# Attention: one key tile of a block's first step is exponentiated by GpSimd as a power of e

### What does this kernel compute?

```python
scores = jnp.einsum('bhqd,bhkd->bhqk', q, k)
scores = scores + bias            # by bucket of the distance k - q, one table per head
attn = jax.nn.softmax(scores.astype(jnp.float32), axis=-1).astype(scores.dtype)
out = jnp.einsum('bhqk,bhkd->bhqd', attn, v)
```

### What does the change do?

In blocks whose first step has three tiles and no band, VectorE copies the third tile's scores from PSUM to `px`, adding the far constant where it is a left step, GpSimd raises e to that power into `pe`, ScalarE takes two tiles of that step in place of three, and TensorE weighs `pe` as the last matmul of the block. `px` and `pe` have one buffer each. The condition holds in four of the five blocks of a head (not in the second, whose first step has two tiles). The core of the diff:

```diff
@@ -1254,6 +1254,9 @@
 
         vx = [ph.sb(f"vx{i}", [128, NKT * 128], BF16) for i in range(2)]
         far = ph.sb("far", [128, H], F32)
+
+        euler = ph.sb("euler", [128, 1], F32)
+        px, pe = ph.sb("px", [128, QW], F32), ph.sb("pe", [128, QW], BF16)
         klo, khi, qlo, qhi, bld = (ph.sems("klo", 2), ph.sems("khi", 2), ph.sems("qlo", 2),
                                    ph.sems("qhi", 2), ph.sems("bld", 2))
         fard, stripd, scd, bscd = (ph.sem("fard"), ph.sem("stripd"), ph.sem("scd"),
@@ -1261,6 +1264,7 @@
         bandd, expd, avd, rrd, aod = (ph.sem("bandd"), ph.sem("expd"), ph.sem("avd"),
                                       ph.sem("rrd"), ph.sem("aod"))
         vxd, vonesd = ph.sem("vxd"), ph.sem("vonesd")
+        pxd, ped, eud = ph.sem("pxd"), ph.sem("ped"), ph.sem("eud")
 
         def classes(q0, qw):
 
@@ -1283,6 +1287,13 @@
 
         seq = [(h, j, t) for h in range(H) for j in range(NB) for t in range(len(plans[j]))]
         NT = len(seq)
+
+        pooled = {}
+        for h in range(H):
+            for j in range(NB):
+                tiles, has_band, _ = plans[j][0]
+                if len(tiles) == 3 and not has_band:
+                    pooled[(h, j)] = len(pooled)
         bands = [0]
         ends = {}
         starts = {}
@@ -1339,7 +1350,17 @@
                 ready_strip(0)
                 for n, (h, j, t) in enumerate(seq):
                     q0, qw = QB[j]
-                    tiles, has_band, _ = plans[j][t]
+                    tiles, has_band, is_left = plans[j][t]
+                    if t == 0 and (h, j) in pooled:
+                        k = pooled[(h, j)]
+                        vector.wait_ge(scd.h, scd.at(n + 1))
+                        if k:
+                            vector.wait_ge(ped.h, ped.at(k))
+                        elif is_left:
+                            vector.wait_ge(fard.h, fard.at(1))
+                        vector.tensor_scalar(px[:, 0:qw], sc[n % 2][:, 1024:1024 + qw],
+                                             far[:, h:h + 1] if is_left else 0.0, None, AL.add
+                                             ).then_inc(pxd.h, pxd.up())
                     if t == 2 and (h or j):
                         normalize(*((h, j - 1) if j else (h - 1, NB - 1)))
                     if t == 3 and j == NB - 1 and h + 1 < H:
@@ -1368,6 +1389,9 @@
                             tensor.wait_ge(ld[s].h, ld[s].at(16 * (h // 2 + 1)))
                     if n >= 2:
                         tensor.wait_ge(expd.h, expd.at(n - 1))
+                        ph_, pj, pt = seq[n - 2]
+                        if pt == 0 and (ph_, pj) in pooled:
+                            tensor.wait_ge(pxd.h, pxd.at(pooled[(ph_, pj)] + 1))
                     for i, kt in enumerate(tiles):
                         p = 64 * (i % 2)
                         ins = tensor.matmul(sc[n % 2][:, 512 * i:512 * i + qw],
@@ -1388,12 +1412,22 @@
                         tensor.wait_ge(vxd.h, vxd.at(h + 1))
                     if t == 0 and b >= 2:
                         tensor.wait_ge(aod.h, aod.at(b - 1))
+                    with_pe = (h, j) in pooled
+                    if t == 0 and with_pe:
+                        tiles = tiles[0:2]
+                    last = n == ends[(h, j)]
                     for i, kt in enumerate(tiles):
                         ins = tensor.matmul(av[b % 2][:, 0:qw],
                                             vx[h % 2][:, 128 * kt:128 * (kt + 1)],
                                             et[n % 3][:, QW * i:QW * i + qw],
                                             start=(t == 0 and i == 0),
-                                            stop=(n == ends[(h, j)] and i == len(tiles) - 1))
+                                            stop=(last and not with_pe and i == len(tiles) - 1))
+                    if last and with_pe:
+                        kt = plans[j][0][0][2]
+                        tensor.wait_ge(ped.h, ped.at(pooled[(h, j)] + 1))
+                        ins = tensor.matmul(av[b % 2][:, 0:qw],
+                                            vx[h % 2][:, 128 * kt:128 * (kt + 1)],
+                                            pe[:, 0:qw], start=False, stop=True)
                     ins.then_inc(avd.h, avd.up())
 
                 scores(0)
@@ -1409,7 +1443,7 @@
                 for n, (h, j, t) in enumerate(seq):
                     qw = QB[j][1]
                     tiles, has_band, is_left = plans[j][t]
-                    k = len(tiles)
+                    k = 2 if t == 0 and (h, j) in pooled else len(tiles)
                     scalar.wait_ge(scd.h, scd.at(n + 1))
                     if n >= 3:
                         scalar.wait_ge(avd.h, avd.at(n - 2))
@@ -1436,7 +1470,21 @@
                     gpsimd.memset(o[:, :, 64 - 64 * i:128 - 64 * i], 1.0
                                   ).then_inc(vonesd.h, vonesd.up())
                 gpsimd.wait_ge(vonesd.h, vonesd.n)
+                gpsimd.memset(euler[:, :], math.e).then_inc(eud.h, eud.up())
+                gpsimd.wait_ge(eud.h, eud.n)
                 v = self.V[:, :].rearrange("p (k c) -> p k c", c=D)
+
+                def powers(h, j):
+
+                    qw = QB[j][1]
+                    k = pooled[(h, j)]
+                    gpsimd.wait_ge(pxd.h, pxd.at(k + 1))
+                    if k:
+                        ph_, pj = [b for b in pooled][k - 1]
+                        gpsimd.wait_ge(avd.h, avd.at(ends[(ph_, pj)] + 1))
+                    gpsimd.tensor_tensor(pe[:, 0:qw], euler[:, 0:1].broadcast_to([128, qw]),
+                                         px[:, 0:qw], AL.pow).then_inc(ped.h, ped.up())
+
                 for h in range(H):
                     s = h % 2
                     if h >= 2:
@@ -1445,6 +1493,13 @@
                     gpsimd.tensor_copy(o[:, :, 64 * s:64 * s + 64],
                                        v[:, :, 64 * h:64 * (h + 1)]
                                        ).then_inc(vxd.h, vxd.up())
+                    if h:
+                        for j in range(NB):
+                            if (h - 1, j) in pooled:
+                                powers(h - 1, j)
+                for j in range(NB):
+                    if (H - 1, j) in pooled:
+                        powers(H - 1, j)
 
 
     def p4_wo(self, ph):
```

### Where does the old version spend its time?

One profiled execution on the slowest core, in us unless ns is written; L12 is line 12 of the kernel. 1 busy time (PEld: TensorE's weight loads), 2 busy tenths in 40 slices (PEclk: granted clock), 3 DMA queues, 4 the chain that ended last, 5 costly groups with the idle time before them and its releaser, 6 DMA issues. The chain is left out here.

```text
span 3318.2 us, 53684 instructions; the slowest of 8 cores (3305.2 to 3318.2 us)
## 1 busy us (share of the span) xinstructions
PE 2852.7 (86%) x14456; PEld 1169.8 (35%) x14456; DVE 2139.4 (64%) x3281; ACT 2324.9 (70%) x3215; POOL 618.1 (19%) x827
## 2 busy tenths in 40 slices
PE   0457999999997995899899999999999765799998
PEld 0143434344343442344322222222222234444443
DVE  5789998998996962223044444444454437999893
ACT  3787776766765642344499999999999605777672
POOL 0013443443442300001000000000000002344220
PEclk9989999999998997999899999999999888999999
DMA  7700112112110114433211211211111251111101
GB/s 233 206 20 26 45 39 71 45 39 61 55 39 33 41 62 147 157 104 91 70 25 24 48 24 25 48 24 31 42 25 25 70 197 33 33 46 39 58 27 64
DMA packets 81442, 206.72 MB, mean 62 GB/s; under 512 B 11385, under 2 KB 23801, under 8 KB 79100
## 3 DMA queue, kind: packets, MB, share of 16 engines
q1 hardware_dynamic: 79992, 203.07, 20.6%
q10 hardware_dynamic: 1156, 0.22, 0.0%
HBM read 157.10 MB, written 46.14 MB: 61 GB/s over the span
## 5 line engine op out<-in xcount | busy, mean ns | idle before, releaser
L1392 PE MATMUL p3av<-p3et,p3vx 128*128 128x410 bf16 (+1 forms) x2560 | 601.8, 342 | 0.5 <-ACT p3et L1426 0.5
L667 PE MATMUL f1psA<-T,f1big 128*128 128x512 fp8e4 x2048 | 490.5, 381 | 9.0 <-ACT f1big L881 7.3
L1373 PE MATMUL p3sc<-p3qd,p3kd 64*128 64x410 bf16 (+1 forms) x2560 | 433.5, 337 | 38.9 <-DMA p3qd<-qscr 13.8
L1424 ACT ACTIVATE p3et<-p3sc 128x820 bf16<-128x820 f32 (+1 forms) x432 | 395.7, 916 | 2.0 <-issue 0.3
L872 ACT ACTIVATE f1cv<-f1H,cbsb,cwsb 128x512 f32<-128x512 f32 x256 | 207.8, 812 | 250.4 <-DVE f1H L561 240.7
L1353 DVE TENSOR_TENSOR p3sc<-p3sc,p3strip 128x410 f32<-128x410 f32 (+17 forms) x432 | 201.9, 467 | 278.3 <-PE p3sc L1373 277.6
L1331 DVE RECIPROCAL p3rr<-p3av 64x410 f32<-64x410 f32 (+1 forms) x80 | 217.5, 2718 | 226.2 <-PE p3av L1392 226.2
L931 POOL COPY f1small<-f1H 128x2 f32<-128x2 f32 x224 | 237.8, 1062 | 630.0 <-DVE f1H L561 430.7
L1429 ACT ACTIVATE p3et<-p3sc 128x1230 bf16<-128x1230 f32 (+3 forms) x288 | 316.1, 1226 | 2.1 <-PE p3sc L1373 1.7
L1392 PEld LDWEIGHTS p3av<-p3et,p3vx 128*128 128x128 bf16 x2560 | 179.6, 98 | 345.4 <-issue 284.8
L667 PEld LDWEIGHTS f1psA<-T,f1big 128*128 128x128 f16 x2048 | 191.7, 97 | 259.2 <-issue 47.5
(11 more groups left out here) (172 smaller groups left out, 4371.5 us busy)
## 6 DMA issues: line engine op xcount, KB each, us to landing
f1big<-w SPq DMA_DIRECT2D x64, 512.0 KB, 10.2
f1big<-x SPq DMA_DIRECT2D x64, 256.0 KB, 4.2
x1s<-f1big SPq DMA_DIRECT2D x64, 256.0 KB, 4.0
p2in<-x1s SPq DMA_DIRECT2D x32, 512.0 KB, 4.6
p3kd<-kscr SPq DMA_DIRECT2D x32, 512.0 KB, 7.3
f1xin<-x SPq DMA_DIRECT2D x27, 512.0 KB
p3qd<-qscr SPq DMA_DIRECT2D x32, 256.1 KB, 7.9
kscr<-p2st SPq DMA_DIRECT2D x64, 128.0 KB, 2.3
```

The costliest lines, as they stand in the source:

```text
L667: ins = tensor.matmul(ps, yq[:, 512 * c + 128 * k:512 * c + 128 * (k + 1)], T2[:, 1024 * c + 512 * h:1024 * c + 512 * (h + 1)], start=Fals ...
L1373: ins = tensor.matmul(sc[n % 2][:, 512 * i:512 * i + qw], kd[s][p:p + 64, 128 * kt:128 * (kt + 1)], qd[s][p:p + 64, q0:q0 + qw], start=Tru ...
L1392: ins = tensor.matmul(av[b % 2][:, 0:qw], vx[h % 2][:, 128 * kt:128 * (kt + 1)], et[n % 3][:, QW * i:QW * i + qw], start=(t == 0 and i == ...
L1424: scalar.activation(dst[:, 1:k, 0:qw], src[:, 1:k, 0:qw], AF.Exp)
```

### How long did it take before?

| what | us |
|---|---|
| median of 3 runs (lowest, highest) | 3317.52 (3316.76, 3324.7) |
| the profiled execution's own time | 3319.73 |
| its span, slowest core | 3318.2 |
| spans of all cores | 3305.2 to 3318.2 |
| busy over the span: TensorE, ScalarE, VectorE, GpSimd | 2852.7, 2324.9, 2139.4, 618.1 |
| attention's exponentials, first and last start | 1643.0 to 2625.3 |
| GpSimd idle ahead of the copies of V, waiting for weighings | 843.0 |

### What happened to the run time?

Slower: a run takes 107.4% more time than it did.

| | before | after |
|---|---|---|
| median, us (lowest, highest; 4 runs each) | 3319.7 (3316.76, 3324.7) | 6906.92 (6847.73, 6945.91) |
| profiled execution: its own time, span | 3319.73, 3318.2 | 6918.2, 6916.7 |
| attention, first to last weighing, us | 1645.1 to 2626.4 | 1734.6 to 6226.1 |
| GpSimd busy, us | 618.1 | 4798.7 |

The ratio is 2.0743, with a 95% interval of 2.0604 to 2.0882: the kernel takes twice as long. In some executions the cores of one half of the chip ran at a lower granted clock and took longer (one of the four after, 10 of the 23 of the kernel before that ran beside the experiments), and the ratios, and all times of the experiments, leave such executions out.

A forecast was written before the change was run, and what follows sets the result against it. In attention ScalarE was taken as the tight engine, with TensorE's pace close behind limiting the gain. Waits of 12 us, plus some 3, less 2, were summed as 3317.5 - 12.5 = 3305 us, range 3294 to 3390.

The forecast's parts named there:

- the power is done when its block ends: In attention: GpSimd's power ends within its block of about 12 us, some 10 for a head's first; hidden at up to 24 ns a column.
- The way to the other side: In attention: at 45 ns a column, 64 powers chained by the single buffer end near 3720 us; 38 in 100 with milder overruns.
- 45 ns a column: The rival's example price of GpSimd's power: 18.5 us a power, 6.4 us over its block.
- its own formula: In attention, the rival's reckoning: each power's overrun of its block, 6.4 us in the example, 64 times, chained by the single buffer.
- ScalarE's freed time counts only up to TensorE's pace: In attention: ScalarE busy 199.13 of 200 us, TensorE 194.91, almost in lockstep; TensorE keeps every matmul, gives back only its waits.
- a ceiling of 23 us: In attention on ScalarE: a left step's exponential falls from 1440 to 1074 ns, 0.37 us, 64 times.
- The sum of 12.5 us for the hidden case: In attention, with the powers hidden inside their blocks: the kernel gains 12.5 us, from 3317.5 to 3305 us.
- 12 us of waits: TensorE's waits behind the first step of left blocks, given back: 48 blocks at about 0.25 us.
- 3 us more: In attention: some 3 us gained because a ScalarE that is ahead also shortens a few later waits.
- 2 us less: In attention: 2 us taken off for the new waits and the four matmuls in the last step.
- the longer wait of the weight load: TensorE's weight load behind a left block's first step waits some 0.2 us more than the usual 0.34.
- VectorE has room for the copy: In attention: VectorE, busy 95.71 of 200 us, can take the added copy of scores.

### Why was the prediction wrong, point by point?

**The main cause.** The kernel went from 3320 to 6907 us because GpSimd's power of 410 columns takes 65.67 us, while the block whose last matmul needs it takes 12 us. Four such powers in each of 16 heads run one behind the other on GpSimd, 4200 us, and TensorE waits 3358.7 us for them, and ScalarE behind it. With the power replaced by a multiplication of the same operands (0.87 us, weights that are no exponentials) and nothing else changed, the kernel took 3307.74 us; with the power on 48 of the 410 columns (8.0 us) it took the same within 0.6 us; with it on 128 columns (20.7 us) 3951.89 us.

**That the power is done when its block ends: this step failed.** The prediction set the condition rightly: the power had some 10 us, so it could cost up to 24 ns a column. No row supported such a price. The only powers in the trace before were one column wide, 567 ns against 256 for an addition, and one width can't be split into a fixed part and a part by column. The split measured since is 0.3 to 0.4 us and 159 ns. By the prediction's own working the row allowed anything up to 311 ns a column, 128 us a power; the condition asked for less than a twelfth of that, and the forecast still gave it 62 chances in 100, with the upper end of its range at 3390 us.

**The way to the other side.** The prediction's strongest rival, with milder overruns given 38 chances in 100, had the mechanism nearly right: a power longer than its block, 64 times, one behind the other. Its example of 45 ns a column was 3.5 times too small; with 159 ns its own formula, 64 times the overrun of 53.6 us over a block of 12.1, gives 3430 us more, 6750 us in all, and 4410 us in attention, 276 us a head. The measured chain is 280.6 us a head, 4490 us. Most of the 5 us between them are what the formula left out, 2.7 for the copy of V with its wait and 1.9 for two steps from a power through VectorE's copy of the scores to the next power; the second block of a head, which has no power, it did count, at 12 us, and 13.5 were measured. The rival named the single buffer as what chains the powers. That wasn't tried alone, and the rows leave it little room: the four powers and the copy are 264.4 of the 280.6 us of a head, one behind the other on one engine, and the 13.5 us are there because TensorE, whose last matmul of a block waits for the power, reaches the third block's scores only near the end of the second (read from the program and its timeline).

**That ScalarE's freed time counts only up to TensorE's pace: right.** With the power out of the way attention shrank from about 981 to 973.5 us, by about 7, against a ceiling of 23 us of exponentials taken off ScalarE.

**The sum of 12.5 us for the hidden case: the right kind, too large for attention.** Its terms, 12 us of waits, 3 us more and 2 us less, add up to 13 and not to 12.5. The first took 48 waits at 0.25 us. The trace before has 32 waits behind the exponentials of left steps, 6.1 us in all, 0.19 us each; the longer wait of the weight load is the same gap seen in another row, not a second one, as the weight loads' idle time fell by the same 6.0 us. The further 3 us for shorter waits later didn't come: the waits behind the other exponentials are 3.1 and 2.5 us with the multiplication, 3.0 and 2.7 before. The times as a whole differ by 10 us (medians 3317.84 and 3307.74 us, ratio 0.9922 to 0.9982), which holds both 7 and 12.5.

**That VectorE has room for the copy: right.** The copy of the scores takes 0.58 to 0.65 us, and with the multiplication in place of the power the other waits of the score matmuls did not grow.

### What carries over to other kernels?

Before work is moved to an engine, the price of that very function on it has to be known at the width at which it will run: one row of one column holds no price by column, and where the plan stands or falls with that price, one look at the function at two widths comes first. Compare the price with the time to the instruction that needs the result, here a block of 12 us; placing that instruction last hides the work up to that time (powers of 8.0 us cost nothing that could be measured) and what goes beyond it is paid in every block (powers of 20.7 us made the kernel 634 us longer). What moving work off the tightest engine can bring is bounded by the waits of the next one for that work, here 6.1 us in an attention stage of 981, which became 7 us shorter, so this change had little to win even with a cheap power.

### What did the runs show of the hardware?

GpSimd's power costs 0.3 to 0.4 us and 159 ns a column, from widths of 1 to 410 columns. At 64 columns it took 10.51 to 10.54 us with 64 partitions as with 128, with scores as with constant data, with one repeated column of e as with a full tile, and with f32 as with bf16 output. On ScalarE the exponentials of the same tile cost 0.37 us (1440 against 1074 ns for three tiles and two), 180 times less than 65.67 us.

The multiplication on GpSimd took 318 ns for 64 columns of a full tile of e and 869 ns for 410 with e as a repeated column, 1.6 ns a column between them, so the power costs about a hundred times as much by column. The Trainium skill, GPSIMD Engine Reference, section 3.1, states 4497 ns for an addition of two f32 tiles of 2048 columns, which is 2.2 ns a column. An estimate by that figure gives 900 ns for 410 columns, and the 869 ns measured come near it; as the two widths here had different operands, they do not settle whether a further column costs less than 2.2 ns.

TensorE's granted clock fell while it waited for powers. In the kernel after, it did nothing for some 53 us up to 2642 us, and the busy times by stretch show the work right behind the wait at 0.50, the lower of its two levels (1.2 GHz), and the work some us later at 1.00 (2.4 GHz); three score matmuls took 0.86 us in the first stretch and 0.52 in the second (columns of the stretches: us, busy PE, PEld, DVE, ACT, POOL, granted clock, DMA share, GB/s).

```profile
2590.00:2642.00 52.00, 0.00 (x0) 0.00 (x0) 0.00 (x0) 0.00 (x0) 51.98 (x1) 0.51 0.00 0
2642.10:2644.50 2.40, 2.38 (x9) 0.48 (x9) 1.77 (x1) 0.93 (x1) 0.00 (x0) 0.50 0.00 0
2646.00:2655.00 9.00, 8.84 (x49) 2.64 (x48) 3.20 (x8) 8.60 (x15) 0.00 (x0) 1.00 0.00 2
```

```profile
2642.56 0.86 PE L1397 MATMUL p3sc<-p3qd,p3kd 64*128 64x410 bf16 x3
...
2646.07 0.52 PE L1397 MATMUL p3sc<-p3qd,p3kd 64*128 64x410 bf16 x3
```

What this costs wasn't tried alone. The steps that run slowly are done some 50 us before the next power is, except in the second block of a head, which stands in the chain; there the gap between two powers is 13.5 us, where a block of the kernel before lasts about 12.
